# Turning the second batch's rows behind two chunks, with GpSimd's subtractions held and casts and a router step moved

**Profiler page.** How to read it: one execution, slowest core, us unless ns; L and a number is a source line. 1 busy time by engine, 2 the same in 40 slices (tenths; PEclk the granted TensorE clock), 3 DMA queues, 4 the chain that set the end, 5 groups by cost and what they waited for, 6 DMA issues and landing times.

```text
span 77.5 us, 1204 instructions
## 1 busy us (share of the span) xinstructions
PE 69.9 (90%) x355; PEld 53.1 (68%) x355; DVE 55.1 (71%) x160; ACT 52.2 (67%) x109; POOL 37.0 (48%) x44
## 2 busy tenths in 40 slices
PE   3998899997779969999949999999999999999960
PEld 1334547995525959878638878888888788789950
DVE  2489589679999455999999549779866566903570
ACT  3365579783677718999999878878788787640000
POOL 5338466644363899202896910003966606390000
DMA  0858789999910000000000799400000000000004
GB/s 8 263 154 226 140 236 365 333 333 333 280 31 4 0 0 0 0 0 0 0 0 8 152 345 282 177 0 0 0 0 0 0 0 0 4 8 0 0 12 123
DMA packets 9234, 7.40 MB, mean 95 GB/s; under 512 B 696, under 2 KB 7308, under 8 KB 9228
## 3 DMA queue, kind: packets, MB, share of 16 engines
q1 hardware_dynamic: 8700, 7.06, 31.0%
q10 hardware_dynamic: 528, 0.26, 1.1%
HBM read 7.04 MB, written 0.28 MB: 94 GB/s over the span
## 4 chain that ended last, share of the span: by engine, by line
PE 62%; DVE 23%; DMA 4%; POOL 3%; issue 3%; ACT 1%; SPq 1%; DVEq 0%; POOLq 0%
PE bank L935 15%; PE bank L931 14%; PE bank L932 14%; DVE hidl L735 6%; PE bank L803 5%; PE bank L995 5%; PE bank L841 4%; DMA xs<-in_x_dram 4%; PE bank L864 3%; POOL rstd L269 2%; DVE w1h L484 2%; DVE hidh L729 2%; DVE zb L597 1%; POOL kvs L274 1%; DVE n2l L628 1%
## 5 line engine op out<-in xcount | busy, mean ns | idle before, releaser
L735 DVE TENSOR_TENSOR hidl<-bank,hidh 128x512 fp32r<-128x512 f32 x28 | 19.0, 685 | 6.9 <-ACT hidh L454 6.7
L447 ACT ACTIVATE bank<-bank,const_cols 128x512 f32<-128x512 f32 x28 | 18.9, 677 | 5.5 <-PE bank L935 5.5
L454 ACT CAST hidh<-bank 128x512 fp32r<-128x512 f32 x26 | 15.9, 611 | 0.0
L931 PE MATMUL bank<-n2h,w1h 128*128 128x512 f32 (+1 forms) x37 | 13.9, 376 | 1.1 <-DVE hidl L735 1.0
L935 PE MATMUL bank<-n2l,w1h 128*128 128x512 f32 (+1 forms) x37 | 13.7, 370 | 0.7 <-DVE n2l L628 0.7
L335 POOL TENSOR_TENSOR pT<-pT 128x512 f32<-128x512 f32 x5 | 6.5, 1306 | 14.7 <-DVE pT L746 14.6
L932 PE MATMUL bank<-n2h,w1l 128*128 128x512 f32 (+1 forms) x37 | 13.4, 361 | 0.0
L282 POOL TENSOR_TENSOR w1l<-w1s,w1h 128x512 fp32r<-128x512 f32 x8 | 10.7, 1340 | 4.0 <-DVE w1h L484 2.1
L932 PE MATMUL bank<-hidh,w2l 128*128 128x512 f32 x28 | 11.1, 395 | 0.0
L935 PE MATMUL bank<-hidl,w2h 128*128 128x512 f32 x28 | 11.1, 395 | 0.0
L931 PE MATMUL bank<-hidh,w2h 128*128 128x512 f32 x28 | 11.0, 394 | 0.0
(11 more groups left out here) (122 smaller groups left out, 110.3 us busy)
## 6 DMA issues: line engine op xcount, KB each, us to landing
w1s<-in_L_ffn_w_dram SPq DMA_DIRECT2D x8, 256.0 KB, 6.2
w2s<-in_L_ffn_w_dram SPq DMA_DIRECT2D x8, 256.0 KB, 6.1
weight_all<-weight_rows SPq DMA_DIRECT2D x7, 256.0 KB, 5.3
kv<-in_ctx_dram ACTq DMA_DIRECT2D x1, 256.0 KB, 2.9
xs<-in_x_dram SPq DMA_DIRECT2D x2, 128.0 KB, 3.2
kv<-in_ctx_dram SPq DMA_DIRECT2D x1, 256.0 KB, 3.7
out_dram<-result SPq DMA_DIRECT2D x2, 128.0 KB, 1.8
mixw<-in_L_ffn_mix_w_dram SPq DMA_DIRECT2D x1, 64.0 KB, 1.7
```

What stands on the lines that cost most here:

```text
L447: nc.scalar.activation(activated(n), chunk_ps(n)[:], ACT.Silu, bias=const_cols[:, n:n + 1]).then_inc(hid_ready, 1)
L454: nc.scalar.copy(hidh[:, n % H_BUFS], activated(n)).then_inc(hidh_ready, 1)
L735: nc.vector.tensor_tensor(hidl[:, n % H_BUFS], activated(n), hidh[:, n % H_BUFS].bitcast(F32), ALU.subtract).then_inc(hidl_ready, 1)
L931: nc.tensor.matmul(ps, high, moving_high, start=start, stop=False)
```

**Timings so far.**

- time, median of 3 runs: 79.62 us (79.46 to 79.86)
- profiled execution: its time, its span: 79.53 us, 77.5 us
- granted TensorE clock: 1.0
- busy: TensorE, VectorE, ScalarE, GpSimd: 69.9, 55.1, 52.2, 37.0 us
- chain that ended last: TensorE, VectorE, DMA, GpSimd: 62%, 23%, 4%, 3%

**Reference program.**

```python
x = x + xattn(layernorm(x), ctx, ctx)            # softmax over 512 keys
r = layernorm(x)
n = layer_norm(r, g1, be1);  y = r + n + (n @ mix_w + mix_b)
n = layer_norm(y, g2, be2).reshape(512, 128)
probs = softmax(n @ router_w);  topw, topi = top_k(probs, 2)
combine = sum(one_hot(topi, 8) * topw[..., None], axis=1)
h = silu(einsum('td,edf->tef', n, w1) + b1)      # 8 experts, 512 hidden features
e = einsum('tef,efd->ted', h, w2) + b2
out = x + y + einsum('te,ted->td', combine, e)
```

**Patch.** TensorE turns the second batch's rows after two chunks of the first batch instead of three. GpSimd's waiting subtractions start when both batches' low halves (n2l) are written, instead of when the rows (u2) are. ScalarE casts the weights of experts 2 and 3, and shifts the last two row blocks, ahead of its activations: four of these pieces stand earlier in its order, three of them taken out of the loop over chunks. VectorE casts the weights of experts 4 to 7 behind chunks 7, 11, 15 and 19 instead of 5, 9, 13 and 17, and does the router's first step behind chunk 0's two halves instead of ahead of them. The operations and their sizes are the same.

```diff
-    HIGH_AT = 5
+    HIGH_AT = 7
+    B0_ALONE = 2
...
             rstd2_of(0)
             rstd2_of(1)
-            pool.wait_ge(u2_dve, T - 1)
+            pool.wait_ge(n2l_ready, B)
             first_low(2)
             second_low(1)
             first_low(3)
...
             half_pT(3)
             act.wait_ge(w2h_ready, 1)
             second_high(1)
+            first_high(2)
             x1_turned(2)
+            first_high(3)
             x1_turned(3)
-            first_high(2)
 
             nc.scalar.activation(warm[:], warm[:], ACT.Silu)
+
+            second_high(2)
 
             act.wait_ge(shift2_ready, 1)
...
             turned_n2(0)
-            first_high(3)
-            second_high(2)
+            second_high(3)
             shifted(0)
             shifted(1)
             turned_n2(1)
+            shifted(2)
+            shifted(3)
...
                 if DVE_HIGH < n <= LAST:
                     high_part(n - 1)
-                if n == 4:
-                    second_high(3)
-                if n == 5:
-                    shifted(2)
-                if n == 6:
-                    shifted(3)
...
             n2_high(1)
             n2_low(1)
-            route_top()
...
             for n in range(LAST):
                 low_part(n)
+                if n == 0:
+                    route_top()
                 if n == ROUTE_AT:
                     route_largest()
...
             turn_u2(0)
             keep_warm(WARM_INPUTS)
-            for n in range(3):
+            for n in range(B0_ALONE):
                 early_hidden(n, 0)
             turn_u2(1)
-            for n in range(3, EARLY):
+            for n in range(B0_ALONE, EARLY):
                 early_hidden(n, 0)
             for n in range(2):
                 early_hidden(n, 1)
```

**Estimate beforehand.** TensorE was taken to bound the kernel where the change acts. First pause 1.05 plus second 0.9 gave 1.95 us saved; 79.62 - 1.95 = 77.67, said as 77.7 us, range 77.2 to 78.6.

**After the run.** The edit saved 3.1% of the run time.

The changed kernel took 77.28 us (median, 77.17 to 77.39) beside 79.74 us (79.46 to 80.0) for the kernel before, a ratio of 0.9692 with a 95% interval of 0.9652 to 0.9733: 2.5 us faster. The prediction said 77.7 us, 77.2 to 78.6.

A forecast was written before the change was run, and what follows sets the result against it.

The forecast's parts named there:

- First pause: TensorE's wait before the third pass of the second batch's first chunk, for the low half; about 1.05 us saved.
- the hold of GpSimd: GpSimd held until both low halves are done: the second batch's subtraction, 1.10 us against 0.42, gives back 0.68 us.
- the earlier turn of the rows: Second batch's rows turned behind two chunks, not three: they and their high and low halves come about 0.35 us earlier.
- Second pause: TensorE's 1.01 us before chunk 11, waiting for a low half behind a 1.35 us weight cast; 0.9 us saved.
- the chain of waits: From the second batch's first chunk on: matmuls back to back, only two pauses longer than 0.5 us left.
- VectorE's earlier start: VectorE starts its chunks earlier, as the router's step no longer precedes chunk 0; no separate size given.
- ScalarE's moved pieces: Casts and shifts taken on earlier fall into ScalarE's idle time; its later chunks come sooner; no separate size.
- The slower outcome: GpSimd still subtracts at both casts, each stretched 0.9; pause before chunks 11 to 13 2.5 us; about 80.4; slower 0.05.
- The middle case: VectorE's chain keeps half the second pause before chunk 11: 78.3 us; no chance of its own given.

**Why the prediction was right, and where a step missed.**

**The main cause.** TensorE had two pauses that were set by VectorE operations held up beside GpSimd subtractions, and the change removed both nearly whole. By the two traces, 1.03 us were saved up to the third matmul pass of the second batch's first chunk (the one that needs the low half of the batch's rows), and 1.25 us ahead of chunk 11; the time fell from 79.74 to 77.28 us. Three edits (GpSimd held until both low halves are written, the rows turned behind two chunks, the casts behind chunks 7, 11, 15 and 19) put on the kernel before by themselves gave 77.03 us, the same ratio to it of 0.9692.

**First pause: right in size, but the two parts hang together.** The prediction gave 0.68 us to the hold of GpSimd and about 0.35 to the earlier turn of the rows, about 1.05 in all; 1.03 was measured. Taken in that order the parts came out: with the hold but the rows turned behind three chunks, the third pass stood 3.18 us behind the first batch's low half, 0.69 less than the 3.87 of the kernel before, and the turn took off another 0.34. The pause itself shrank from 1.00 us between the second and the third pass to 0.20, where passes of this size that wait for nothing stand 0.11 to 0.12 apart; the other 0.23 us lie ahead of the second pass, and come from the earlier turn. What the prediction doesn't say is that the turn is worth nothing without the hold. With the turn alone on the kernel before nothing was saved (ratio 1.0009); with the hold alone undone in the changed kernel the whole 1.02 us came back at the third pass. The subtraction of two SBUF tensors was not stretched by a fixed amount: it ended 0.28 to 0.29 us behind the end of GpSimd's subtraction, whether it had started 0.46 us behind GpSimd's start (1.10 us long, kernel before) or 0.10 us behind it (1.45 us long, rows turned early without the hold).

The Trainium skill, page SBUF — State Buffer, section Who interferes with whom, has it that a VectorE instruction with two SBUF inputs contends with a GpSimd instruction that reads SBUF, that the contention is an exclusive lock, and that the order of issue decides which of the two blocks. The traces here agree as far as the end goes: GpSimd had started first, and 0.28 to 0.29 us of the 0.42 that the operation takes alone was left after GpSimd's end, in the kernel before, with the casts' later place alone, with the turn alone and with the hold undone.

**Second pause: under-sized.** The prediction counted 0.9 us, from a row that shows 1.01 us of idle time ahead of chunk 11, because by its sum the low half of chunk 6, for which chunk 11 waits, would be only 0.1 to 0.2 us ahead. The idle time in that row counts from the end of the transpose ahead of it (38.55 + 0.27 = 38.82 us), while chunk 11 can start 0.03 us after the transpose has started, as it does in the changed kernel: the pause was 1.25 us. And a small margin takes nothing off the gain as long as the low half is in time: it ended 0.44 us ahead of chunk 11 in the changed kernel and 0.06 us ahead with the three edits alone, at the same ratio of the times. This term, 0.35 us short, is most of what put the forecast of 77.7 us above the measured 77.28. With the casts' later place alone on the kernel before, 1.25 us were saved (the mean of two executions against the median of before).

**The chain between the pauses was misread.** The prediction calls the chain of waits from the second batch's first chunk on matmuls back to back, with two pauses in it. TensorE did pause only twice, but the chain that ended last in the kernel before runs from 29.93 to 39.78 us through VectorE alone (the router's steps, the halves of chunks 0 to 6, the cast); some of its lines:

```profile
29.93 0.20 DVE negtop L635
...
37.57 1.27 DVE w1h L484
38.91 0.19 issue
39.10 0.69 DVE hidl L735
39.83 0.50 PE bank L931
```

So the pause ahead of chunk 11 is what VectorE was behind at the end of this whole stretch. The 1.03 us of the front could reach the end because VectorE's chain, too, starts from the second batch's first matmuls and came earlier with them: the margins of 0.44 and 0.06 us ahead of chunk 11 are smaller than that. In the changed kernel the chain through the same stretch is TensorE's alone.

**What the second pause was made of.** In the kernel before, the weight cast ahead of the low half of chunk 6 took 1.35 us beside a GpSimd subtraction that ended at 38.56 us; it ended 0.27 us later. In the changed kernel with the casts put back behind chunks 5, 9, 13 and 17 it took 0.42 us, as GpSimd had ended at 35.27 us, and chunk 11 started 0.34 us behind the transpose instead of 1.28 (77.69 us in all). So the change removes the collision twice over: it moves the casts off the critical low half, which by itself removed the pause on the kernel before, and GpSimd's subtraction is done sooner, which with the casts in their old place left a quarter of it.

**VectorE's earlier start and ScalarE's moved pieces gave margin, not time.** The prediction named the router's later step and ScalarE's idle time as helps. (Six of ScalarE's pieces stand earlier, four casts and two shifts, not four as the part on the change says; three of the six come out of the loop.) Without these edits, with the other three alone, the time is as good, so they hold no part of the gain that the runs can show. They are why GpSimd is done sooner: its last held subtraction ended at 35.25 us in the changed kernel and at 37.56 with the three edits alone, where GpSimd waited 1.23 and 0.90 us for rows that ScalarE shifts.

**The slower outcome that the prediction named**, about 80.4 us, was that GpSimd, starting later, would still subtract when the casts come. It started 1.8 us later, at 27.29 instead of 25.52 us, but no longer waited for ScalarE between its sums, and the last of its held subtractions ended at 35.25 us, 3.3 us ahead of the casts at 38.57. The middle case, in which half of the second pause stays, was put at 78.3 us; by the prediction's own terms it comes to about 78.1 (79.62 - 1.05 - 0.45).

**What to carry to other kernels.**

When a VectorE operation shows two durations in one trace, look for the GpSimd operation that covers the longer one and compare the ends: if in several traces the one ends a fixed time behind the other, as here 0.27 to 0.29 us, starting it a little earlier saves nothing, and taking the two apart in time does. Size a pause of TensorE by the distance of two issues, as against the same distance where nothing waits, not by the idle time in its row alone. And look whether the chain between two pauses is TensorE's at all. Where several edits of one change each remove the same collision, try the few that touch the critical wait by themselves; the rest may give only margin.

**What was not expected of the hardware.**

The granted clock of TensorE fell in some executions. One trace shows where, that of the execution profiled with the rows turned early alone: TensorE was idle for 0.94 us up to 28.19 us, ahead of the third pass, kept a granted clock of 1.00 until 29 us, and then fell to 0.50, the 1.2 GHz level (us; busy us of PE, PEld, DVE, ACT and POOL; granted clock; DMA share; GB/s):

```profile
28.20:29.00 0.80, 0.80 (x7) 0.80 (x8) 0.00 (x0) 0.39 (x1) 0.80 (x1) 1.00 0.00 0
29.00:30.00 1.00, 1.00 (x10) 1.00 (x10) 0.21 (x2) 0.84 (x2) 1.00 (x2) 0.93 0.00 0
30.00:31.00 1.00, 1.00 (x7) 1.00 (x7) 0.97 (x3) 0.63 (x2) 1.00 (x3) 0.50 0.00 0
31.00:32.00 1.00, 1.00 (x5) 0.90 (x5) 1.00 (x2) 1.00 (x5) 0.33 (x1) 0.50 0.00 0
32.00:33.00 1.00, 1.00 (x4) 0.81 (x3) 0.97 (x3) 1.00 (x3) 0.00 (x0) 0.50 0.00 0
33.00:34.00 1.00, 1.00 (x5) 0.78 (x5) 0.96 (x7) 1.00 (x3) 0.00 (x0) 0.87 0.00 0
```

In that kernel the fall cost little, as VectorE's chain held chunk 11 back anyway: chunk 11 started at 39.95 us, 0.03 behind the transpose, and the four of its ten executions with a mean clock of 0.978 took 79.60 us (median) beside 79.54 for the others. Where the second pause is gone the fall shows in full: with the casts' later place alone, the two executions with a mean clock of 0.978 took 1.4 us more than the other two, and with the hold undone in the changed kernel the one took 1.4 us more than the other three.

A mean clock of 0.978 was found in 12 of 38 executions of the four kernels that keep the first pause (5 of 20 of the kernel before), and in none of 16 of the four without it (the whole change, its three edits alone, the casts put back, the rows turned behind three chunks with the hold). That the first pause brings the fall is likely by this, but not shown: only one trace shows the place of a fall, and in two others TensorE was idle just as long (0.95 us with the hold undone) or nearly (0.72 us in the kernel before) and the clock stayed at 1.00.
